# DLRM tower on one core: one code body for four tiles in TensorE's loop, one buffer of gathered rows, and the first two tables loaded and looked up singly

## The diff under test

TensorE's loop runs from 1 to 4 and has one body for all tiles. The turns of the next tile stand in it under a branch for "not the last tile", the look-ups of the late tables under one for "the first tile"; the semaphores of tile 0 are kept apart from those of the later tiles, so that in the loop every wait is for a value in the loop's register. The fillers of the last tile (`keep_busy`) are gone. The turns of groups 0 and 1 stand together, and so do those of groups 2 and 3.

The gathered rows have one buffer of 20 columns, the late tables' first; a gather of tile t waits for the turns of tile t-1 that read the same columns. Before, it waited for those of tile t-2.

The first two tables come in two DMAs, and each has its own cast, its own lower part, its own masks of 512 columns and its own run of matmuls, where before the two went in step. Packing and keeping of looked-up rows is shared out anew between ScalarE and VectorE.

```diff
-EMB_TILES = 2
+AHEAD = 3
-EARLY_GROUPS = {0: [0], 1: [1, 2], 2: [3, 4]}
+EARLY_GROUPS = {0: [0], 1: [1, 2, 3], 2: [4]}
-KNOWN_ON_DVE = 4
+KNOWN_ON_DVE = 6
...
-        emb = sb("emb", [P, COLUMNS[0] + COLUMNS[1], D])
+        emb = sb("emb", [P, COLUMNS, D])
-        look_banks = [half_bank, l1_bank, half_bank, half_bank, l1_bank]
+        look_banks = [l1_bank, half_bank, l1_bank, half_bank, l1_bank]
...
+            n = single * D
+            for r in range(2):
+                sp.dma_start(raw(r), early[0][:, r * n:(r + 1) * n]).then_inc(s_table[r], 16)
...
-                    if t >= EMB_TILES:
-
-                        pool.wait_ge(s_tr, NG * (t - EMB_TILES) + g + 1)
+                    turned = [h for h, (c, m) in enumerate(groups(t - 1)) if c < first + n]
+                    pool.wait_ge(s_tr, NG * (t - 1) + turned[-1] + 1)
...
+            def look_up_first():
+                for r in range(2):
+                    pe.wait_ge(s_high, r + 1)
+                    for k in range(single):
+                        pe.wait_ge(s_mask, r * single + k + 1)
+                        nc.tensor.matmul(looked(r), split(high, r)[:, k * D:(k + 1) * D], made_single(r, k),
+                                         start=(k == 0), stop=False)
+                        if k == AHEAD - 1:
+                            pe.wait_ge(s_low, r + 1)
+                        for i in range(0 if k == AHEAD - 1 else k, k + 1) if k >= AHEAD - 1 else ():
+                            nc.tensor.matmul(looked(r), split(low, r)[:, i * D:(i + 1) * D], made_single(r, i),
+                                             start=False, stop=(i == single - 1)).then_inc(s_used, 1)
...
-            with nc.tensor.Fori(0, TILES) as i:
-                products()
-                for t in range(TILES):
-                    with nc.tensor.If(i == t):
-                        after_products(t)
+            with nc.tensor.Fori(1, TILES + 1) as p:
...
+                    nc.tensor.transpose(pt_bank[k][0:K_PAIRS, 0:P], pairs_s[:, k, :],
+                                        ident[:]).then_inc(s_ptr, 1)
                     if k == 0:
-                        if last:
-                            keep_busy(BUSY_AMONG_PAIRS)
-                        else:
-                            turn(t + 1, 1)
+                        with nc.tensor.If(p < TILES):
+                            turn_next(p, 0)
+                            turn_next(p, 1)
...
-                if not last:
-                    turn(t + 1, 2)
+                with nc.tensor.If(p < TILES):
+                    turn_next(p, 2)
+                    turn_next(p, 3)
...
-                if not last:
-                    turn(t + 1, 4)
-                    if t == 0:
+                with nc.tensor.If(p < TILES):
+                    turn_next(p, 4)
+                    with nc.tensor.If(p == 1):
                         for b in range(EARLY_PAIRS, len(PAIRS)):
                             look_up(b)
-                    ready(t + 1)
+                        pe.wait_ge(s_known, 6)
+                        pe.wait_ge(s_last_act, 2)
+                        pe.wait_ge(s_last_dve, 2)
+                    pe.wait_ge(s_pack[3], p)
+                    pe.wait_ge(s_pack[4], p)
...
+            take_last(EARLY_PAIRS - 1, 0)
+            pack_group(0, 4)
+            keep_last(EARLY_PAIRS - 1)
+            lower_part(EARLY)
+            lower_part(EARLY + 1)
...
             upper_parts(3)
-            pack_group(0, 2)
-            keep(2)
-            act.wait_ge(s_known, EARLY)
-            nc.scalar.copy(*pack_known(0, EARLY - 1, 2)).then_inc(s_known_act, 1)
-            pack_group(0, 3)
-            pack_group(0, 4)
+            take_and_keep_last(EARLY_PAIRS - 1)
             upper_parts(4)
```

More of the change, by code:

```diff
@@ L28 @@
 GATHERED = TABLES - RESIDENT
-GROUPS = [[(f, 4, 1 + RESIDENT + f) for f in (0, 4, 8, 12)] + [(GATHERED, LATE, 1 + EARLY)]] + [
-    [(f, n, 1 + RESIDENT + f) for f, n in ((0, 4), (4, 4), (8, 4), (12, 3), (15, 1))]] * (TILES - 1)
+COLUMNS = LATE + GATHERED
+FIRST_SLOT = 1 + EARLY
+FIRST_GROUPS = [(0, 4), (4, 4), (8, 4), (12, 4), (16, 4)]
+LATER_GROUPS = [(4, 4), (8, 4), (12, 4), (16, 3), (19, 1)]
 NG = 5
 T_BANKS = 3
-COLUMNS = [sum(n for _, n, _ in groups) for groups in GROUPS]
-EMB_TILES = 2
 PAIRS = [(r, r + 1) for r in range(0, RESIDENT, 2)]
@@ L75, in build, with masks_to @@
     first_step = [sum(n_rows[a] for a, _ in PAIRS[:b]) for b in range(len(PAIRS) + 1)]
+    single = n_rows[0]
+    assert AHEAD <= single and 2 * MASKS > single
+    def masks_to(step):
+        return step + min(step, single)
     with ExitStack() as ctx:
@@ L120, in build @@
         s_other_ids = sem("s_other_ids")
-        s_table = [sem(f"s_table{b}") for b in range(len(PAIRS))]
+        s_table = [sem(f"s_table{i}") for i in range(1 + len(PAIRS))]
         s_dense = sem("s_dense")
@@ L124, in build @@
         s_col = sem("s_col")
-        s_gather = [[sem(f"s_gather{t}_{g}") for g in range(NG)] for t in range(TILES)]
+        s_gather_first = [sem(f"s_gather_first{g}") for g in range(NG)]
+        s_gather = [sem(f"s_gather{g}") for g in range(NG)]
         s_first = sem("s_first")
@@ L134, in build @@
         s_known = sem("s_known")
[L135 to L138, removed]
+        s_known_first = sem("s_known_first")
+        s_last_act = sem("s_last_act")
+        s_last_dve = sem("s_last_dve")
+        s_l1_free_act = sem("s_l1_free_act")
+        s_l1_free_dve = sem("s_l1_free_dve")
         s_tr = sem("s_tr")
+        s_pack_first = [sem(f"s_pack_first{g}") for g in range(NG)]
         s_pack = [sem(f"s_pack{g}") for g in range(NG)]
@@ L143, in build @@
         s_wrap = sem("s_wrap")
-        s_pick_dve = sem("s_pick_dve")
-        s_pick_act = sem("s_pick_act")
+        s_pick = [sem(f"s_pick{k}") for k in range(K_TILES)]
         s_ptr = sem("s_ptr")
-        s_pair_dve = sem("s_pair_dve")
-        s_pair_act = sem("s_pair_act")
+        s_pair = [sem(f"s_pair{k}") for k in range(K_TILES)]
         s_l1 = sem("s_l1")
@@ L181, in made, with made_single @@
             return mask[:, step % MASKS, :, samples(b)]
-        def gathered_rows(t):
-            first = t % EMB_TILES * COLUMNS[0]
-            return emb[:, first:first + COLUMNS[t], :]
+        def made_single(r, k):
+            i = r * single + k
+            return mask[:, i // 2 % MASKS, i % 2, :]
         def partners(k):
@@ L200, in group_bank, with groups @@
             return t_bank[g % T_BANKS]
+        def groups(t):
+            return LATER_GROUPS if t else FIRST_GROUPS
         def pack(t, g):
-            _, n, slot = GROUPS[t][g]
-            return (slots(slot, n), group_bank(g)[:, 0:n * P].rearrange("d (f q j) -> d q j f", f=n, q=QUADS))
+            first, n = groups(t)[g]
+            return (slots(FIRST_SLOT + first, n),
+                    group_bank(g)[:, 0:n * P].rearrange("d (f q j) -> d q j f", f=n, q=QUADS))
         def pack_known(t, first, n):
@@ L226, in _ @@
             sp.dma_start(ids_h[:, 0:2, :], first_ids.partition_broadcast(P)).then_inc(s_first_ids, 16)
[L227 to L231, removed]
+            n = single * D
+            for r in range(2):
+                sp.dma_start(raw(r), early[0][:, r * n:(r + 1) * n]).then_inc(s_table[r], 16)
+            sp.dma_start(ids_h[:, 2:, :], other_ids.partition_broadcast(P)).then_inc(s_other_ids, 16)
+            for b in range(1, EARLY_PAIRS):
+                sp.dma_start(table[:, b, 0:2 * n_rows[2 * b] * D], early[b]).then_inc(s_table[1 + b], 16)
             sp.dma_start(known[:, 0, :], dense_t).then_inc(s_dense, 16)
@@ L249, in _ @@
             pool.wait_ge(s_ids, 16)
-            for t in range(TILES):
-                column = sum(COLUMNS[:t])
-                for g, (first, n, _) in enumerate(GROUPS[t]):
-                    if t >= EMB_TILES:
-                        pool.wait_ge(s_tr, NG * (t - EMB_TILES) + g + 1)
-                    for f in range(first, first + n):
+            for g, (first, n) in enumerate(FIRST_GROUPS):
+                for c in range(first, first + n):
+                    nc.gpsimd.indirect_dma_start(
+                        out=emb[:, c, :], out_offset=None, in_=gathered[c],
+                        in_offset=bass.IndirectOffsetOnAxis(ap=ids_sb[:, c:c + 1], axis=0),
+                    ).then_inc(s_gather_first[g], 16)
@@ L257, in _ @@
+            for t in range(1, TILES):
+                column = COLUMNS + (t - 1) * GATHERED - LATE
+                for g, (first, n) in enumerate(LATER_GROUPS):
+                    turned = [h for h, (c, m) in enumerate(groups(t - 1)) if c < first + n]
+                    pool.wait_ge(s_tr, NG * (t - 1) + turned[-1] + 1)
+                    for c in range(first, first + n):
                         nc.gpsimd.indirect_dma_start(
-                            out=gathered_rows(t)[:, f, :], out_offset=None, in_=gathered[f],
@@ L280, in look_up, with turn, turn_first, turn_next @@
```

(84 more changed lines are left out.)

139 lines of the change are left out of this document (70 added, 69 removed).

## What the kernel has to compute

```python
# 512 samples, 26 tables with rows of 128 floats (1000 to 125000 rows)
e = jnp.stack([tbl_0[ids[:, 0]], ..., tbl_25[ids[:, 25]]], axis=1)
combined = jnp.concatenate((dense[:, None, :], e), axis=1)              # 27 slots of 128
interactions = jnp.einsum('bfd,bgd->bfg', combined, combined)
iu, ju = jnp.triu_indices(27, k=1)
z = jnp.concatenate((dense, interactions[:, iu, ju]), axis=1)           # 128 + 351
h = jnp.concatenate([z, dense], axis=1)                                 # 607
h = jnp.maximum(h @ W_top1 + b_top1, 0.0)                               # 512
h = jnp.maximum(h @ W_top2 + b_top2, 0.0)                               # 256
y = h @ W_top3                                                          # 1
```

## Where the time went without the edit

| | |
|---|---|
| time, median of 3 runs | 171.52 us (168.19 to 171.57) |
| profiled execution, its own time | 165.95 us |
| span of the profile | 164.1 us |
| mean granted TensorE clock | 0.802 |
| busy: PE, PEld, DVE, ACT, POOL | 62%, 54%, 36%, 24%, 42% |
| chain: PE | 53% |
| chain: another core or an unknown queue | 17% |
| chain: issue | 16% |

### Profiler output for the unedited kernel

How to read it: one execution, slowest core, us unless ns; L and a number is a source line. 1 busy time by engine, 2 the same in 40 slices (tenths; PEclk the granted TensorE clock), 3 DMA queues, 4 the chain that set the end, 5 groups by cost and what they waited for, 6 DMA issues and landing times.

```text
span 164.1 us, 3395 instructions
## 1 busy us (share of the span) xinstructions
PE 102.5 (62%) x1508; PEld 88.9 (54%) x1508; DVE 59.7 (36%) x99; ACT 39.4 (24%) x70; POOL 69.1 (42%) x74
## 2 busy tenths in 40 slices
PE   6339999687184000005499315999339977995895
PEld 6326787565143000004499203999339957894893
DVE  0259983771134221000052101997104530831411
ACT  3043134008500000066023000034101820551121
POOL 4778787777777777244027772710000000000000
PEclk9999999968957655555559965599955996998799
DMA  4999999311211122101001221110000000000000
GB/s 82 352 410 398 414 374 394 100 43 47 56 47 49 48 60 52 34 16 48 4 4 48 55 57 36 36 28 0 6 4 0 0 0 0 0 0 0 0 0 1
DMA packets 4059, 13.55 MB, mean 83 GB/s; under 512 B 1553, under 2 KB 1553, under 8 KB 3410
## 3 DMA queue, kind: packets, MB, share of 16 engines
q1 hardware_dynamic: 1730, 8.95, 14.5%
q0 software_dynamic: 2176, 4.46, 9.5%
q10 hardware_dynamic: 144, 0.01, 0.1%
HBM read 13.42 MB, written 0.00 MB: 82 GB/s over the span
## 4 chain that ended last, share of the span: by engine, by line
PE 53%; another core or an unknown queue 17%; issue 16%; ACT 6%; DMA 4%; DVE 2%; SPq 0%; ACTq 0%
PE prod L276 14%; PE bank L297 10%; PE prod L311 8%; PE bank L276 7%; PE bank L291 5%; PE prod L376 5%; DMA table<-in_early 4%; ACT high L511 2%; PE bank L384 2%; ACT known L503 1%; ACT xT L498 1%; DVE mask L424 1%; ACT xT L526 1%; PE bank L304 1%
## 5 line engine op out<-in xcount | busy, mean ns | idle before, releaser
L257 POOL DMA_INDIRECT emb<-in_tbl,ids_sb x64 | 63.9, 998 | 36.0 <-issue 18.3
L424 DVE TENSOR_SCALAR mask<-ids_h,col_sb 128x1024 fp32r<-128x1024 int16 (+1 forms) x42 | 28.6, 718 | 31.9 <-remote 18.6
L311 PE MATMUL prod<-xT 128*27 128x27 f32 x1024 | 13.8, 226 | 35.7 <-ACT xT L498 23.3
L311 PEld LDWEIGHTS prod<-xT 128*27 128x27 f32 x1024 | 12.9, 141 | 37.2 <-issue 37.2
L276 PE MATMUL prod<-mask,high 128*128 128x512 f32 (+1 forms) x48 | 23.5, 490 | 10.4 <-ACT high L511 5.2
L276 PE MATMUL prod<-mask,low 128*128 128x512 f32 (+1 forms) x48 | 22.8, 475 | 2.3 <-issue 2.3
L276 PEld LDWEIGHTS prod<-mask,high 128*128 128x128 f32 x48 | 12.2, 254 | 13.4 <-DVE mask L424 6.3
L459 DVE STREAM_TRANSPOSE inter_s<-prod 128x288 f32<-128x288 f32 (+1 forms) x8 | 4.6, 611 | 34.4 <-PE prod L311 34.4
L276 PEld LDWEIGHTS prod<-mask,low 128*128 128x128 f32 x48 | 12.2, 255 | 5.2 <-issue 3.5
L433 DVE TENSOR_TENSOR low<-table,high 128x1024 fp32r<-128x1024 f32 (+1 forms) x10 | 12.8, 1281 | 2.7 <-issue 2.7
L276 PE MATMUL bank<-mask,high 128*128 128x384 f32 (+1 forms) x36 | 13.1, 365 | 0.1
(11 more groups left out here) (44 smaller groups left out, 88.8 us busy)
## 6 DMA issues: line engine op xcount, KB each, us to landing
table<-in_early SPq DMA_DIRECT2D x3, 1024.0 KB, 7.0
w_sb<-in_weights SPq DMA_DIRECT2D x1, 1792.0 KB
table<-in_late SPq DMA_DIRECT2D x2, 640.0 KB
ids_h<-in_other_ids SPq DMA_DIRECT2D x1, 1024.0 KB
emb<-in_tbl,ids_sb POOLq DMA_INDIRECT x64, 2.5
table<-in_late SPq DMA_DIRECT2D x2, 512.0 KB
ids_h<-in_first_ids SPq DMA_DIRECT2D x1, 256.0 KB, 5.0
known<-in_dense_t SPq DMA_DIRECT2D x1, 256.0 KB
```

Of the source, the lines that this page charges most:

```text
L257: nc.gpsimd.indirect_dma_start(out=gathered_rows(t)[:, f, :], out_offset=None, in_=gathered[f], in_offset=bass.IndirectOffsetOnAxis(ap=ids ...
L311: mm = nc.tensor.matmul(prod[SLOT_PITCH * q:SLOT_PITCH * q + SLOTS, i, 0:SLOTS], x, x, start=True, stop=True)
L424: nc.vector.tensor_scalar(made(step, b), ids_h[:, 2 * b:2 * b + 2, samples(b)], col_sb[:, row:row + 1], None, ALU.is_equal).then_inc(s_mas ...
```

## Timing with the edit

New time over old: 0.897, so faster.

| | before | after |
|---|---|---|
| time, median of 10 runs each | 167.64 us (163.42 to 171.57) | 152.35 us (146.42 to 157.71) |
| ratio after/before | | 0.897, 95% interval 0.876 to 0.918 |
| profiled execution | 165.95 us | 148.39 us |
| span | 164.1 us | 146.6 us |
| mean granted TensorE clock | 0.802 | 0.849 |

What follows compares the result with a forecast made beforehand. Engines standing still, not arithmetic or tables, were taken to bound the kernel's first half. The terms: 171.5 - 16 - 2 + 3.5 + 3 = 160 us, put at 159 for fewer TensorE fetches; range 148 to 171.

Steps and rivals of the forecast that it cites:

- the first step: Before tile 0's products: with one buffer, the gap of 51 to 71 us has no gathers, so ScalarE's wait ends earlier.
- the long wait of ScalarE: Before tile 0's products: ScalarE stands 28.1 us, until 71.3 us, taken for late instruction fetches held up while gathers run.
- the stands in the rest of tile 0: At 88 to 100 us, ScalarE and VectorE stand 7.3 and 8.5 us beside gathers; forecast to stay.
- The long wait before tile 0 ends with the gathers: Before tile 0's products: ScalarE's 28.1 us stand, held up by the third tile's gathers, ends once these move later.
- The size of that step: 16 us: Tile 0's products, which start at 74.5 us, start about 16 us earlier, most of the 20.3, if the fetch lands.
- The stall beside the next tile's gathers stays: Near 88 to 100 us: ScalarE's and VectorE's 7.3 and 8.5 us stay, as the third tile's gathers now run there.
- Later gathers cost 3.5 us of waits and 3 us of branches and fetches: Later tiles: 20 us of gathers against a 13.9 us iteration cost 3.5 us; body branches and fetches beside gathers 3 us.
- Tables loaded singly give 2 us: At the early look-ups: loading the first two tables singly starts them some 2 us earlier, out of a 7.0 us wait.
- One body of code needs fewer fetches: 1 us: On TensorE: one body of code needs fewer instruction fetches, taking the forecast from 160 to 159 us.

## Looking back

### Why the forecast had the direction and the first step right, and the cause and the sizes wrong

**The step that failed.** Two steps of the forecast failed in their mechanism. It took the long wait of ScalarE for instructions that come late, where TensorE's own signals and matmuls are held up: TensorE ended the matmul in question at 49.5 us and ScalarE got its signal at 71.3. And it put the stands in the rest of tile 0 at no gain, where that stretch shrank by 9.9 us. In place of its terms (16 and 2 us gained, 3.5 and 3 lost, 1 gained by fewer fetches, 12.5 in all) the two timelines have 18.3 us gained to the end of tile 0's products, 9.9 in the rest of tile 0, 1.5 in the late look-ups, 13.6 lost in tiles 1 and 2, and 1.4 gained in tile 3, 17.5 in all.

**The main cause.** TensorE is held up while GpSimd's indirect gathers are in flight, and with one buffer of gathered rows 16 of them no longer follow straight on those of tile 1, so tile 0's products are done 18.3 us earlier (63.7 us of the span, 82.0 before), for 13.6 us lost again in tiles 1 and 2. The kernel before with nothing changed but the one buffer took 157.44 us, a ratio of 0.958 (0.947 to 0.969), about four tenths of the measured 10.3%. About as much again goes with the one body of code: with four bodies put back into the kernel after it took 156.82 us in place of 152.35, though these runs overlap. The hold-up itself was isolated: with the gathers of tiles 1 to 3 left out of the kernel after, it took 112.62 us in place of 152.35, and with plain copies of as many bytes in their place 115.52 us. What in a gather does it stays open.

**The long wait before tile 0 ends with the gathers.** The forecast said that ScalarE's 28.1 us wait was held up by the gathers of the third tile (tile 2, counted from 0), and would end when they moved. This was right. It took the wait for ScalarE's own instructions that came late, and this was wrong: TensorE had finished the matmul that ScalarE waited for at 49.5 us, and its signal reached ScalarE at 71.3. Matmuls behind it in TensorE's program had run by 51.2 us, VectorE got signals of steps that ended at 38.4 and 39.3 us only at 56.5 and 64.2, and the trace has no instruction packet between 52 and 65 us (one of 0.01 MB begins between 65 and 66, in a queue that the profile ties to no engine). After the change the third tile's products drag for 9.3 us with no instruction packet at all. The kernel before does have instruction packets: queue q8 has six with 0.10 MB in all. The two of 117 to 123 us take 2.3 us together (2.4% of 16 engines in 6 us), and one of them lies in the stand of 4.7 us at the end of the loop's first pass. That the stand is the wait for this packet was not shown, and none of the six begins in the 28 us wait. That gathers delay the fetching of instructions was a supposition of the forecast that no run shows.

**The size of that step: 16 us.** Tile 0's products start 28.9 us earlier, not 16, and then drag for 13.5 us, since tile 1's gathers still run; to their end the gain is 18.3 us. The forecast had 16, and this term is nearly right in sum, with two errors that cancel: it moved the start to the end of the gathers and had the products run freely from there. That the sum is near is luck in part. The start also moves with what the buffer does not touch: with one buffer alone the products started at 42.2 us and with two buffers and four bodies put back into the new kernel at 41.0, and what followed the gathers was their end, 59.7 and 82.6 us.

**The stall beside the next tile's gathers stays.** This was wrong. The forecast kept ScalarE's and VectorE's 7.3 and 8.5 us in tile 0's layers at no gain. This is the term most mis-sized (nothing, against 9.9 us): after the change the rest of tile 0 takes 9.2 us in place of 19.1, for a gain of 9.9 that the sum did not have. The next tile's gathers begin 3 us after the products in both kernels, so it is not their time. With the new order of turns (two groups at a time, none between layers 2 and 3) the stand in front of layer 3 is absent from tile 0 in the four traces that have gathers there: of the change, with four bodies, with two buffers, and with the first tables in step. With the old order it is there twice, in the kernel before (4.7 and 3.7 us) and in that kernel with one buffer (4.8 and 2.2 us). So it goes with the order of work; what in it does this was not isolated, and tile 1 has such a stand in the new order too (3.5 us). Nor is the gain of this stretch a gain of the whole: the kernel before with one buffer needs 17.7 us for the rest of tile 0 and the kernel after with four bodies 9.5, yet they take 157.44 and 156.82 us, as in the second of them the third tile's products drag (8.8 us) where in the first they do not.

**Later gathers cost 3.5 us of waits and 3 us of branches and fetches.** This was too little. The 3 us were the author's estimate, and no run measures branches and fetches beside gathers. (The forecast's own numbers, 20 us of gathers against a tile of 13.9 us, leave 6.1 us and not 3.5; it does not say why it took less.) They cost 4.7 us in tile 1 and 8.9 in tile 2, 13.6 in all, twice the 6.5 of the forecast. Not as waits for rows: as products of tile 2 that take 12.1 us in place of 3.1, and as stands of 3.5 us before tile 1's layer 3 and 3.1 us behind it.

**Tables loaded singly give 2 us.** They give nothing. The third pair's look-ups start at 32.7 us (30.7 before), as TensorE stands 2.75 us for a gathered group that is turned in front of them; with the first two tables in step again the kernel took 145.20 us, a ratio to before of 0.876 where the change has 0.909 (both of medians; the runs overlap).

**One body of code needs fewer fetches: 1 us.** By the medians it is worth more: with four bodies in the kernel after it took 156.82 us, 4.5 us more by the medians, 6 by the ratios to before; of this 3.3 us are one stand in front of tile 1's products (4.5 against 1.2 us) with an instruction packet of 0.02 MB in it, which takes 1.0 us. The pages have six instruction packets in queue q8 before and with four bodies (0.10 MB), and four after (0.07 MB). The spreads are wide, and the rest is not placed.

**The sum.** The forecast was 159 us, 12.5 below the 171.5 known then, and the measurement is 15.3 below a median that ten runs put at 167.64: 9.1% by these medians (10.3% by the ratio in the table), where 159 would have been 5.2% of it. The baseline of three runs, two of them at the upper end, was taken for the middle.

### What to carry to other kernels

Where GpSimd issues indirect gathers, ask what TensorE does beside them: here 257 small matmuls took 18.1 us with gathers beside their first 10 us, and 4.8 us without, and a signal for which ScalarE waited came 21.8 us after its matmul. A second buffer that lets gathers run ahead can lose more than the waits it removes: the kernel before had a ratio of 0.958 with one buffer against two. When an engine stands on an event that the profile cannot name, look whether the engine that should have signalled finished long before (here at 49.5 us, for a wait that ended at 71.3), and whether all waiters resume at once (here ScalarE and VectorE at 90.31 us), before blaming the waiter's instructions. Check which data the next stage really waits for before loading another operand earlier: here TensorE stood 2.75 us for gathered rows, not for tables.

### What the runs showed of the hardware that was not expected

- While indirect gathers were in flight, TensorE's small fp32 matmuls came singly or in groups of up to six, 0.7 to 2.8 us apart, after the first 32 to 38 (45 in the kernel before), against 9 to 13 ns apart with no gather (257 in 2.33 to 3.21 us). Full pace came back 2.9 us after GpSimd's last gather instruction had ended in the kernel after, 5.0 us with two buffers.
- TensorE's signals arrived up to 25 us after the matmul had ended (39.3 to 64.2 us), in order. Yet 32 look-up matmuls of 512 columns ran beside gathers from 32.7 to 41.3 us in the kernel after, and their last signal was there within 0.8 us (VectorE went on at 42.07). What makes the difference stays open, as does what in a gather does it.
- Plain copies from SyncE, 48 of 64 KB, at 33 to 58 GB/s, slowed no matmul of the products: 115.52 us against 112.62 without any.
- At the end of TensorE's first pass through the loop the kernel after, with one body, stood 1.2 us, from the end of the last copy to the next products (90.75 to 91.92 us), with no instruction packet of 0.02 MB in it. The four kernels with four bodies behind branches stood 4.5 to 4.7 us. In each an instruction packet of 0.02 MB begins in the stand, 1.5 to 1.7 us after its start (118.6 us before, 96.2 with one buffer, 91.7 with four bodies, 111.4 with two buffers), and another 0.1 to 0.3 us after its end.
